# Mixing stage: where the two Gelus of a sequence's gate stand in ScalarE's order, and the mean square in TensorE's

### What is the reference?

```python
gate_in = concatenate([hidden_states, fir_s, fir_l, delta_out], -1)        # 512 wide
hid = gelu(gate_in @ W_fuse1 + b_fuse1, approximate=False)                 # 256 wide
logits = (hid @ W_fuse2 + b_fuse2).reshape(b, l, H, 4)
p_raw = sigmoid(logits[..., 3])
floor = MIN_FLOOR + (MAX_FLOOR - MIN_FLOOR) * (1.0 - p_raw)
p_val = (1.0 - floor) * p_raw
others = softmax(logits[..., :3] / exp(others_log_tau)[..., None], -1)
p_ctx = (1.0 - p_val)[..., None] * others
o = p_ctx[..., 0:1] * fir_s + p_ctx[..., 1:2] * fir_l + p_ctx[..., 2:3] * delta_out + p_val[..., None] * v
o = o * rsqrt(mean(o * o, -1) + EPS) * norm_w
s = o.reshape(b, l, H * DV) @ W_o
x = x + s * silu(ffn(xn))          # then layernorm and the second layer
```

### Which lines change?

In `body` of TensorE the second half of the gate's hidden layer is put ahead of the mean square. In `body` of ScalarE the first Gelu is put behind the root and the spread, next to the second. Nothing else differs; the operations and their sizes stay.

```diff
@@ TensorE
             def body(b, r, gate, paths_on, out_on, _):
                 if gate:
                     fuse_hidden(b, 0)
+                    fuse_hidden(b, 1)
                 if out_on:
                     mean_square(b - 2)
-                if gate:
-                    fuse_hidden(b, 1)
                 if paths_on:
                     path_weights(b - 1, 1 - r)
                 if gate:
@@ ScalarE
                     exponentials(b - 1)
                 if out_on:
                     squares(b - 2, r)
-                if gate:
-                    fuse_gelu(b, r, 0)
                 if out_on:
                     root(b - 2)
                 if paths_on:
                     path_spread(b - 1, 1 - r)
                 if gate:
+                    fuse_gelu(b, r, 0)
                     fuse_gelu(b, r, 1)
                 if b % 2 == 0 and 2 <= b <= NB:
                     gate_pair(b // 2 - 1)
```

### What did one profiled run look like?

How to read it: one execution, slowest core, us unless ns; L and a number is a source line. 1 busy time by engine, 2 the same in 40 slices (tenths; PEclk the granted TensorE clock), 3 DMA queues, 4 the chain that set the end, 5 groups by cost and what they waited for, 6 DMA issues and landing times.

```text
span 1392.9 us, 21898 instructions
## 1 busy us (share of the span) xinstructions
PE 1130.2 (81%) x6730; PEld 893.4 (64%) x6730; DVE 1111.3 (80%) x2318; ACT 847.1 (61%) x1252; POOL 732.0 (53%) x472
## 2 busy tenths in 40 slices
PE   3979999687999999888558887888777878888773
PEld 1446767576999996455445654665666666666672
DVE  5277775998799998877654556999899989999995
ACT  2589983343444444655344457877788877778753
POOL 0056885001000003777200009999899989999994
PEclk9979996799999999988679998999899999999976
DMA  8003446657555541111200000000000000000002
GB/s 264 4 25 77 88 92 160 181 151 221 132 135 129 127 96 37 44 45 44 92 1 1 0 0 0 1 1 1 2 0 0 0 1 0 0 0 1 1 1 61
DMA packets 176394, 77.25 MB, mean 55 GB/s; under 512 B 111389, under 2 KB 166566, under 8 KB 175910
## 3 DMA queue, kind: packets, MB, share of 16 engines
q1 hardware_dynamic: 171802, 65.39, 18.4%
q0 software_dynamic: 4496, 10.76, 2.5%
HBM read 49.04 MB, written 27.07 MB: 55 GB/s over the span
## 4 chain that ended last, share of the span: by engine, by line
PE 41%; DVE 31%; ACT 10%; issue 9%; DMA 3%; SPq 2%; POOL 2%; DVEq 1%; ACTq 0%; POOLq 0%
DVE RF L1867 9%; PE bank L552 7%; DVE RW L787 7%; ACT bank L659 4%; PE bank L539 3%; DVE RP L761 3%; PE bank L529 2%; DMA RH<-xs_d 2%; PE bank L1278 2%; PE bank L1105 2%; DVE RP L758 2%; PE bank L1179 2%; PE bank L482 2%; PE bank L1169 2%; PE bank L1079 1%
## 5 line engine op out<-in xcount | busy, mean ns | idle before, releaser
L440 POOL TENSOR_TENSOR RW<-RW 128x1024 f32<-128x1024 f32 x256 | 494.1, 1967 | 175.5 <-ACT RW L641 143.8
L787 DVE SCALAR_TENSOR_TENSOR RW<-RW,RP,bank 128x1024 f32<-128x1024 f32 x256 | 313.5, 1277 | 36.4 <-ACT bank L659 35.7
L659 ACT ACTIVATE bank<-RW 128x1024 f32<-128x1024 f32 x256 | 259.8, 1025 | 53.0 <-DVE RW L787 38.4
L552 PEld LDWEIGHTS bank<-con,RW 128*128 128x128 f32 x2048 | 239.5, 147 | 68.6 <-issue 34.9
L552 PE MATMUL bank<-con,RW 128*128 128x128 f32 x2048 | 264.4, 283 | 20.2 <-DVE RW L787 16.0
L995 POOL DMA_INDIRECT RK<-ys_d,slot x64 | 70.2, 1098 | 234.7 <-DMA ys_d<-RH 210.4
L1867 DVE SCALAR_TENSOR_TENSOR RF<-RV,small,RF 128x512 f32<-128x512 f32 x208 | 156.1, 751 | 6.3
L539 PE MATMUL bank<-RK 128*128 128x128 f32 x512 | 88.0, 342 | 90.0 <-DVE RK L777 90.0
L539 PEld LDWEIGHTS bank<-RK 128*128 128x128 f32 x512 | 80.9, 249 | 114.0 <-issue 83.3
L1476 ACT ACTIVATE RH<-bank,eb 128x256 f32<-128x256 f32 x156 | 63.5, 471 | 38.7 <-PE bank L1169 26.6
L1179 PE MATMUL bank<-RW,RH 128*128 128x128 f32 x624 | 79.1, 281 | 3.2 <-ACT RH L1476 2.5
(11 more groups left out here) (264 smaller groups left out, 2141.2 us busy)
## 6 DMA issues: line engine op xcount, KB each, us to landing
RW<-in_w SPq DMA_DIRECT2D x78, 256.0 KB, 2.9
xs_d<-RS SPq DMA_DIRECT2D x1, 4992.0 KB, 17.2
RH<-xs_d SPq DMA_DIRECT2D x39, 128.0 KB, 3.0
ys_d<-RH SPq DMA_DIRECT2D x39, 128.0 KB, 2.9
klv_d<-RA SPq DMA_DIRECT2D x8, 512.0 KB
RH<-klv_d SPq DMA_DIRECT2D x16, 256.0 KB, 3.5
RA<-in_x SPq DMA_DIRECT2D x4, 512.0 KB, 6.1
klv_d<-RT SPq DMA_DIRECT2D x8, 256.0 KB
```

The source lines that it names most:

```text
L440: pool.tensor_tensor(Z[:, h].rearrange("p (i j) -> p i j", i=NK), sim[:, q % 2, h, 0, :].unsqueeze(2).to_broadcast([P, NK, NK]), sim[:, q ...
L552: mm = pe.matmul(pb[2 + e // 4][:, (e % 4) * P:(e % 4 + 1) * P], Z[:, h, e * P:(e + 1) * P], ident, start=(h == 0 and e % 4 == 0), stop=(h ...
L659: act.activation(SG[:, h % RING, :], Z[:, h, :], ACT.Sigmoid).then_inc(S("sg_done"), 1)
L787: dve.scalar_tensor_tensor(Z[:, h, :], Z[:, h, :], t8[:, q % 2, h, 7:8], SG[:, h % RING, :], ALU.is_ge, ALU.mult).then_inc(S("mk_done"), 1)
```

### What were the times without the change?

| | us |
|---|---|
| time, median of 3 runs (1392.38 to 1398.85) | 1393.48 |
| the profiled execution's own time | 1394.69 |
| its span in the trace | 1392.9 |
| TensorE (PE) matmul busy | 1130.2 (81%) |
| VectorE (DVE) busy | 1111.3 (80%) |
| ScalarE (ACT) busy | 847.1 (61%) |
| GpSimd (POOL) busy | 732.0 (53%) |

### What did the forecast say?

The mixing stage's chain between turns' transposes was taken as the bound, VectorE ending even turns and TensorE odd ones. Waits of 6.1 and 1.4 us made 7.5 us, plus 1 us for clock; forecast 1402 us, range 1395.5 to 1411.

### Did it help?

Slower: a run takes 0.55% more time than it did.

The kernel got slower by about half a per cent. The medians are 1397.26 us with the change and 1391.68 us before, 20 runs each, 5.6 us apart, and the ratio is 1.0055 with a 95% interval of 1.003 to 1.0079. The ratio is taken from the fast runs of both kernels, so it is not the quotient of these medians (1.0040). The runs with the change go from 1391.2 to 1415.4 us, those without from 1378.0 to 1400.4 us.

A forecast was written before the change was run, and what follows sets the result against it.

The forecast's parts named there:

- the loss is over 0.5%: Whole kernel: slower by over 0.5% given 0.60, within 0.5% 0.34, faster by over 0.5% 0.06.
- The wait of 3.07 us: Mixing stage, odd turns: TensorE waits through VectorE's transpose 0.72, root 0.23, spread 1.89 and hand-overs 0.23 us.
- 1.4 us in turn 3: Turn 3: cost left of the 3.07 us wait after earlier waits of 0.74 and 0.95 us are used up.
- 6.1 us of waiting in turns 5 and 7: Turns 5 and 7: matmuls moved ahead of the mean square leave TensorE waiting 3.07 us in each.
- 1 us for the clock: Longer TensorE waits, including turn 2's merged idle, may lower its clock; likeliest cost 1 us, a slow turn 2 several.
- the even turns: Mixing stage: VectorE ends last in even turns, taking the mean square late, so TensorE's order has slack there.
- 7.5 and 1 us: Mixing stage: 7.5 us sums the waits of turns 3, 5 and 7; 1 us is the clock allowance.
- The root's table load off the path: ScalarE: one of two Gelu table loads leaves a turn and the root's load moves off the path.
- VectorE's weighing hides nearly all of that: Both Gelus behind the spread delay the logits by about 0.6 us, which VectorE's weighing hides.
- The way to the other side: Turns 5 and 7: clock holds, TensorE reaches the mean square early, table load saved pays; 1392 us, no separate chance.

### Why the time came out near the forecast, and which steps of it did not hold

The stage runs in turns. In each, TensorE makes the gate's hidden layer of one sequence in two halves, the mean square of another, the transposes of the path weights of a third, and then logits and projection. The transposes need ScalarE's spread of the path weights, which stands behind the root in ScalarE's order.

The main cause of the loss is TensorE's order. With the second half of the hidden layer ahead of the mean square, TensorE has nothing left to do while VectorE transposes the mean square and ScalarE takes the root and spreads the weights. It waits 3.04 us ahead of the path transposes of the odd turns, and behind that wait its clock is down from the start of the transposes or falls while they run. With that order alone, ScalarE's left as it was, the kernel took 1397.4 us, 1.006 of the time before (1.0026 to 1.0094); the whole change took 1.0055 of it (1.003 to 1.0079). With ScalarE's order alone it took 1.0014 (0.999 to 1.0037).

That 1397.26 us lies near the forecast of 1402 us is in part luck: the waits were priced too high and the low clock too low, as the steps below show. Whether the loss is over 0.5%, to which the prediction gave 0.60, stays open, as the interval goes from 0.3% to 0.79%.

**The wait of 3.07 us: right, and 1.4 us in turn 3: near.** The prediction added transpose, root, spread and hand-overs to 3.07 us of TensorE waiting. The traces with the change show 3.04 us in turns 3, 5 and 7. Of turn 3 it charged 1.4 us, as two small waits of the kernel before would be used up, and they are gone. From turn 2's transposes to turn 3's it took 2.66 us more; 1.71 us of that are slower transposes of turn 2, which leaves 0.95 us.

**6.1 us of waiting in turns 5 and 7: mis-sized.** The prediction charged both turns the whole wait, as TensorE ended odd turns and had no slack there. It took that from a trace in which low clock ran from the transposes of turn 4 into the hidden layer of turn 5. In a second trace of the unchanged kernel the clock was back sooner, the chain of turn 5 went over GpSimd, Gelu and root, and TensorE had waits like those of turn 3: 0.74 and 0.96 us in turn 5, 1.04 and 0.96 us in turn 7. Against that trace the order takes 3.04 - 0.74 - 0.96 = 1.34 us from turn 5 and 1.04 us from turn 7. In the first trace with the change, the transposes of turns 4 to 5 and 6 to 7 even came 0.6 and 1.1 us closer together, as the clock was back by the logits: the extra 3.04 us was paid, and more than that of low clock was saved.

**1 us for the clock: the step that failed most.** The prediction put 1 us on slower work behind the longer waits. In the first trace with the change the transposes of turns 2, 3, 5 and 7 took 3.67, 3.48, 3.44 and 3.38 us instead of 1.96 us: 6.1 us on the path. In turns 4 and 6 the shorter low stretch gave back 3.7 and 4.1 us (logits, projection and hidden layer together 9.8 us each time instead of 13.4 and 13.9 us), and the stage was 4.74 us longer in all. In a second trace of the very same program the low clock outlasted the transposes in turns 2 to 7, and the stage took 181.02 us instead of 171.49 us. TensorE then ended the even turns too, which the prediction had left to VectorE: in turns 4 and 6 it waited 3.04 us ahead of the transposes instead of 6.1 us. Against the two stages of the kernel before, 166.75 and 161.81 us, the change so costs between 4.7 and 19.2 us by the pair that is taken, and the measured loss, 0.0055 x 1391.68 = 7.7 us by the ratio, lies between.

Most alike are the first trace with the change and the second without, as in both the clock was back by the logits of turns 4 and 6. Their stages are 171.49 - 161.81 = 9.68 us apart. The waits of turns 3, 5 and 7 make 1.34 + 1.34 + 1.04 = 3.7 us and the slower transposes of turns 2, 3, 5 and 7 6.1 us, 9.8 us together. The prediction had 7.5 and 1 us for these two: errors of opposite sign, whose sum came close.

The granted clock shows both patterns, low clock for the transposes alone and low clock into the hidden layer. Windows of TensorE in the first trace with the change, transposes of turn 4 and then the rest up to turn 5 (stretch, us, busy us of PE, PEld, DVE, ACT, POOL, PEclk, DMA share, GB/s):

```profile
606.10:609.80 3.70, 3.66 (x18) 3.67 (x18) 0.00 (x0) 3.67 (x4) 2.79 (x4) 0.50 0.21 53
609.80:623.50 13.70, 10.66 (x44) 6.01 (x42) 11.63 (x27) 6.98 (x10) 10.35 (x11) 0.99 0.19 51
```

The same in the second trace of the same program, from the transposes of turn 4 to the middle of the hidden layer, and the rest up to turn 5:

```profile
616.60:629.40 12.80, 12.77 (x48) 9.77 (x49) 8.08 (x23) 8.36 (x10) 10.13 (x10) 0.60 0.18 50
629.40:637.10 7.70, 4.66 (x11) 1.72 (x10) 2.43 (x4) 2.24 (x3) 5.06 (x6) 1.00 0.20 53
```

0.50 is the lower of the two levels, 1.2 GHz, and 1.00 the upper, 2.4 GHz. In the first trace the clock is low for the transposes and full behind them; in the second the mean is 0.60 over 12.8 us, in which TensorE was hardly idle (busy for 12.77 us). There the first microsecond of the transposes was still granted 1.00, and the stretch from 617.6 to 619.2 us 0.51, so the fall came within them. The engine had waited 6.14 us ahead of the one and 3.04 us ahead of the other.

How often each pattern comes is not shown. The granted clock averaged over a run gives a hint: it was 0.904 in the trace of 181.02 us, and 0.917 and 0.913 in the two of 171.5 us (one of them from a further profile of the changed kernel). Of the 20 timed runs of the changed kernel six had 0.907 or less and took 1400.1 to 1415.4 us; the others had 0.909 or more and took 1391.2 to 1399.6 us.

**That the waits cost through the clock is shown by filling them.** The changed kernel with filler matmuls behind the mean square in turns 2 to 7 (6 in odd turns, 13 in even ones, into columns that nobody reads) took 1.0001 of the time before (0.9977 to 1.0025), with the transposes of all six turns at 1.91 to 1.97 us. It keeps the order of the change, and the loss is gone. That doesn't make the order free: its waits take the 3.7 us named above, and the filler also holds the clock in turns 4 and 6, where the kernel before loses it as well, so it gives back more clock than the change took. The same filler in the kernel before, which would tell the two apart, was not run, and how the loss of 7.7 us splits between wait and clock stays open to a few microseconds.

The Trainium skill, "TensorE: Matmul & The Clock Gate", section "HAM oscillation — how this bites in real kernels", describes waits of TensorE after which the next work starts at the lower clock, and advises to restructure so that the engine stays busy. The runs agree: in the first trace with the change the transposes took 3.4 to 3.7 us behind each wait of turns 2 to 7, and with most of each wait filled 1.91 to 1.97 us.

**The root's table load off the path: true, and worth nothing.** The prediction had one Gelu load fewer in a turn and the root's load moved out of the way. Six loads of 1.283 us are gone. With ScalarE's order alone the stage took 166.37 us against 166.75 us, because the remaining load and both Gelus now stand between the spread and the logits, 0.6 us later than one Gelu alone. VectorE's weighing hides nearly all of that, as was forecast: in turn 2 the logits ended 4.54 us behind the start of the transposes, and the weighing had ended 4.49 us behind it in the kernel before. The Trainium skill, "ScalarE activation tables: per-element evaluation and per-set limits", section "What a function is on this engine", says that functions of two sets are one load of 1283 ns apart and functions of one set need none. The trace agrees: the Gelus' line has 14 loads before and 8 after, each of 1283 ns.

**The way to the other side**, a clock that holds through the closed-up matmuls, so that TensorE reaches the mean square early enough, was half there. The clock did hold through the hidden layer in two of three traces of the change (6.87 us on the chain for both halves in the first of them). The wait behind the mean square then took more than that gave.

### What carries over to other kernels?

Before moving work ahead of an operation whose result goes round other engines, ask what the engine has left to do until the answer returns: here 3.43 us of the hidden layer's matmuls had covered a round trip of 3.04 us. On TensorE price such a wait with what runs behind it at half clock, here some 1.5 us of transposes for each wait in the mild case and 9.5 us more of the stage in the other (181.02 against 171.49 us). Taking table loads off ScalarE gained nothing here, as the load that was left came to stand behind the spread, ahead of the logits. And one trace of a stage with idle TensorE is only one of its clock patterns: take a second before summing.

### What had not been expected of the hardware

One program, run again, had a stage of 171.49, 181.02 and 171.47 us in three traces. Behind the wait of 6.6 us in turn 2, the low clock ended with the transposes in two traces (logits 2.05 and 2.03 us) and lasted beyond them (logits 3.44 us) in the third, and that pattern then kept to itself through turn 7. The kernel before varied likewise, 166.75 and 161.81 us. The Trainium skill, "TensorE: Matmul & The Clock Gate", section "What's actually happening", says that the window by which the monitor sets the clock runs freely and isn't reset by a kernel's start. No run here shows the monitor itself; two patterns from one program agree with it.

Nor did the clock fall behind long waits alone. In the second trace of the kernel before, four matmul instructions of turn 1's hidden layer took 3.39 us instead of 1.88 us, at a granted clock of 0.53 from 546.3 to 549.5 us, and TensorE had waited for no more than 0.78 us at a time since the stage began. With the waits filled, the hidden layer of turn 4 took 7.95 us instead of 6.87 us, and the waits in the turn before it were 0.45 and 0.53 us. Why it fell there stays open.
